# Projections taken once in f32 instead of three times in f32r, 1/sigma moved from x into the weights, and the attention output copied by VectorE

**Profile.** How to read it: one execution, slowest core, us unless ns; L and a number is a source line. 1 busy time by engine, 2 the same in 40 slices (tenths; PEclk the granted TensorE clock), 3 DMA queues, 4 the chain that set the end, 5 groups by cost and what they waited for, 6 DMA issues and landing times.

```text
span 855.9 us, 43193 instructions; the slowest of 8 cores (847.3 to 855.9 us)
## 1 busy us (share of the span) xinstructions
PE 727.2 (85%) x16600; PEld 598.2 (70%) x16600; DVE 709.2 (83%) x3304; ACT 699.7 (82%) x2658; POOL 636.5 (74%) x1706
## 2 busy tenths in 40 slices
PE   0000079999999899999999999999999999999996
PEld 0000067888878788888888788788888888888875
DVE  5677968888888788888888888788888888888884
ACT  0000018899899799999999999999999999999995
POOL 6150015766778688888988888888888888888883
PEclk9999999999999999999999999999999999999999
DMA  8999955224323232333233323332333233223101
GB/s 257 321 330 333 322 155 165 57 60 116 105 51 108 86 101 56 102 101 100 56 102 103 101 57 101 92 101 52 105 102 90 65 105 102 53 53 92 30 17 51
DMA packets 44588, 97.45 MB, mean 114 GB/s; under 512 B 10208, under 2 KB 29152, under 8 KB 41312
## 3 DMA queue, kind: packets, MB, share of 16 engines
q1 hardware_dynamic: 42528, 94.54, 37.6%
q10 hardware_dynamic: 1856, 0.15, 0.2%
HBM read 52.18 MB, written 8.39 MB: 71 GB/s over the span
## 4 chain that ended last, share of the span: by engine, by line
PE 80%; issue 9%; DMA 3%; ACT 2%; ACTq 2%; POOL 2%; DVE 1%; POOLq 0%; DVEq 0%
PE s_bank L399 19%; PE t_bank L419 17%; PE o_bank L447 15%; PE kq_bank L349 12%; PE th_bank L419 6%; PE v_bank L374 6%; PE y_bank L459 5%; ACTq L501 2%; DMA bias_raw<-pce_d 2%; ACT probs L543 1%; POOL bias_all L610 1%; DMA bias_raw<-bias_raw 1%; ACT pt_sb L551 1%; DVE probs L752 0%; DVE o_parts L772 0%
## 5 line engine op out<-in xcount | busy, mean ns | idle before, releaser
L649 POOL TENSOR_SCALAR probs<-probs,inv_sum 128x144 f32<-128x144 f32 x1024 | 374.7, 385 | 95.1 <-DVE inv_sum L761 95.1
L543 ACT ACTIVATE probs<-probs,minus_max 128x144 f32<-128x144 f32 x1024 | 410.0, 408 | 0.5 <-DVE minus_max L752 0.4
L752 DVE CUSTOM_DVE_ANT_0 probs<-s_bank,bias_all 128x144 f32<-128x144 f32 x1024 | 253.2, 302 | 69.1 <-PE s_bank L399 66.5
L638 POOL TENSOR_TENSOR q_diag<-q_all,head_mask 128x128 f32<-128x128 f32 x512 | 200.8, 423 | 22.7 <-ACT q_all L532 22.7
L419 PE MATMUL t_bank<-ident,probs 128*128 128x128 f32 x1024 | 209.9, 287 | 5.9 <-DVE pt_sb L768 2.5
L543 ACT ACTIVATION_READ_ACCUMULATOR probs<-probs,minus_max 128x1 f32 x1024 | 199.0, 194 | 0.0
L399 PE MATMUL s_bank<-k_all,q_diag 64*32 64x144 f32 x8192 | 187.2, 289 | 7.1 <-issue 3.1
L768 DVE COPY pt_sb<-t_bank 128x512 f32<-128x512 f32 x256 | 174.9, 683 | 3.2 <-PE t_bank L419 3.2
L419 PEld LDWEIGHTS t_bank<-ident,probs 128*128 128x128 f32 x1024 | 115.8, 141 | 64.4 <-issue 48.7
L551 ACT ACTIVATE pt_sb<-th_bank 64x512 f32<-64x512 f32 x256 | 151.0, 590 | 10.0 <-PE t_bank L419 8.3
L399 PEld LDWEIGHTS s_bank<-k_all,q_diag 64*32 64x32 f32 x8192 | 110.4, 106 | 51.0 <-issue 29.6
(11 more groups left out here) (57 smaller groups left out, 691.3 us busy)
## 6 DMA issues: line engine op xcount, KB each, us to landing
k_all<-x_image_d SPq DMA_DIRECT2D x64, 512.0 KB, 11.4
v_all<-v_stage SPq DMA_DIRECT2D x288, 64.0 KB, 2.1
v_all<-v_all SPq DMA_DIRECT2D x98, 128.0 KB, 2.5
x_band<-x_d SPq DMA_DIRECT2D x9, 1024.0 KB, 5.8
y_strip<-x_own_d SPq DMA_DIRECT2D x8, 1024.0 KB, 6.3
out_d<-y_strip SPq DMA_DIRECT2D x7, 1024.0 KB, 5.1
v_all<-v_all SPq DMA_DIRECT2D x14, 160.0 KB, 2.7
out_d<-y_strip SPq DMA_DIRECT2D x1, 768.0 KB, 3.9
```

Of the source, the lines that this page charges most:

```text
L543: nc.scalar.activation(w, w, ACT.Exp, bias=minus_max[:, J % 2, n:n + 1], scale=-1.0, accum_out=row_sum[:, J % 2, n:n + 1]).then_inc(exp_do ...
L638: ins = nc.gpsimd.tensor_tensor(q_diag[:, J % 2, g, r].rearrange("p i (h q) -> p h i q", h=2), q.unsqueeze(1).to_broadcast([PARTS, 2, 4, QB]),
L649: nc.gpsimd.tensor_scalar(w, w, inv_sum[:, J % 2, n:n + 1], 1.0, ALU.mult, ALU.mult).then_inc(normed, 1)
L752: nc.vector.tensor_tensor_reduce(out=window(J % 2, i, r), in0=s_bank[r][:, WIN_KEYS * (i % 2):WIN_KEYS * (i % 2 + 1)].rearrange("p (c k) - ...
```

**Old kernel.**

| | before |
|---|---|
| time, median of 3 runs | 858.67 us (855.85 to 919.23) |
| profiled execution, its own time | 857.73 us |
| span of the slowest core in it | 855.9 us (all cores 847.3 to 855.9) |
| granted TensorE clock, mean of a core | 0.994 to 1.000 |
| PE busy | 727.2 us (85%) |
| VectorE / ScalarE / GpSimd busy | 709.2 (83%) / 699.7 (82%) / 636.5 us (74%) |
| chain of waits | PE 80%, issue 9%, DMA 3%, the others 8% |

**Reference program.**

```python
xn = _gn(x)
proj = xn @ w_in.T + b_in                  # 128 -> 768: q, k, v
scores = einsum('bhvnqd,bhvnkd->bhvnqk', q, k) * scale - (bias + cut)
attn = softmax(scores)
out = einsum('bhvnqk,bhvnkd->bhvnqd', attn, v)
return x + (out @ w_out.T + b_out)
```

**Modification.** Five things change. The projections of x and of the attention output are one f32 matmul each instead of three of f32r. The input weights are multiplied once by 1/sigma (the K part by VectorE, Q and V by GpSimd), and TensorE reads x straight from the loaded band, so that the scaling and splitting of x on VectorE is gone. The attention output is copied once, by VectorE, and ScalarE no longer takes part. The splitting of the weights on GpSimd is gone. x has three band buffers instead of two; a buffer is now freed by the matmuls that read it, and the third band is loaded at step 4 instead of 11.

```diff
@@ -69,11 +69,11 @@
 WARM_UP, STAY_WARM = 40, 12
 AHEAD = 3
 EARLY = 2
+X_BANDS = 3
 
 
 def build(nc, x_image, x, x_own, w_in_t, b_in_c, w_out_t, b_out_c, pce, ident_d, group_avg_d, head_mask_d, edge_d, out):
     f32 = mybir.dt.float32
-    f32r = mybir.dt.float32r
     ACT = mybir.ActivationFunctionType
 
     ctx = ExitStack()
@@ -88,8 +88,8 @@
             return ctx.enter_context(nc.semaphore(name))
 
 
-        w_parts = sb("w_parts", [PARTS, 2, 3 * HD], f32r)
-        w_out_parts = sb("w_out_parts", [PARTS, 2, HG, CH], f32r)
+        w_scaled = sb("w_scaled", [PARTS, 3 * HD])
+        w_out = sb("w_out", [PARTS, HG, CH])
         b_in = sb("b_in", [PARTS, 3 * HG])
         b_out = sb("b_out", [PARTS, 1])
         ident = sb("ident", [PARTS, PARTS])
@@ -109,9 +109,8 @@
         bias_raw = sb("bias_raw", [PARTS, 2, WIN, WIN])
         bias_all = sb("bias_all", [PARTS, 2, 2, 3, WB, WB, QB])
 
-        x_band = sb("x_band", [PARTS, 2, PIECES, PIECE_TOKENS])
+        x_band = sb("x_band", [PARTS, X_BANDS, PIECES, PIECE_TOKENS])
         y_strip = sb("y_strip", [PARTS, 2, PAIRS, PAIR_TOKENS])
-        xh_parts = sb("xh_parts", [PARTS, 2, 2, PIECE_TOKENS], f32r)
 
 
         k_all = sb("k_all", [PARTS, HG, KCB, KB, QB])
@@ -123,7 +122,6 @@
 
         raw_weights = v_stage[:].rearrange("p s h c -> p (s h c)")
         w_in = raw_weights[:, 0:3 * HD]
-        w_out = raw_weights[:, 3 * HD:3 * HD + HG * CH].rearrange("p (g c) -> p g c", g=HG)
 
         stat_in = k_all[:].rearrange("p g c b k -> p (g c b k)")[:, 0:STAT_BUFS * STAT_ROWS * WIDTH].rearrange(
             "p (b n) -> p b n", b=STAT_BUFS)
@@ -141,7 +139,7 @@
 
 
         pt_sb = sb("pt_sb", [PARTS, 2 * PT_OWN + PT_SHARED, 2, HEADS, QB])
-        o_parts = sb("o_parts", [PARTS, 2, HG, PAIR_TOKENS], f32r)
+        o_sb = sb("o_sb", [PARTS, HG, PAIR_TOKENS])
 
         kq_bank, v_bank, o_bank, y_bank = pb("kq_bank"), pb("v_bank"), pb("o_bank"), pb("y_bank")
         s_bank = [pb("s_bank0"), pb("s_bank1")]
@@ -156,9 +154,10 @@
         mean_ready, mean_seen, bias_ready = sem("mean_ready"), sem("mean_seen"), sem("bias_ready")
         out_bias_made, out_bias_ready = sem("out_bias_made"), sem("out_bias_ready")
         cleared_pool = sem("cleared_pool")
-        x_loaded, y_loaded = [[sem(f"{name}{b}") for b in range(2)] for name in ("x_loaded", "y_loaded")]
+        x_loaded = [sem(f"x_loaded{b}") for b in range(X_BANDS)]
+        y_loaded = [sem(f"y_loaded{b}") for b in range(2)]
         y_stored = sem("y_stored")
-        xh_rounded, xh_split = sem("xh_rounded"), sem("xh_split")
+        q_scaled, k_scaled, v_scaled = sem("q_scaled"), sem("k_scaled"), sem("v_scaled")
         k_made, k_shifted, k_ready = sem("k_made"), sem("k_shifted"), sem("k_ready")
         q_made, q_biased, q_ready = sem("q_made"), sem("q_biased"), sem("q_ready")
         v_made, v_ready, v_shifted = sem("v_made"), sem("v_ready"), sem("v_shifted")
@@ -166,7 +165,7 @@
         s_made, biased, exp_done, inverted, normed = (
             sem("s_made"), sem("biased"), sem("exp_done"), sem("inverted"), sem("normed"))
         t_made, pt_act, pt_dve = sem("t_made"), sem("pt_act"), sem("pt_dve")
-        o_made, o_ready, o_split, y_made, y_ready = sem("o_made"), sem("o_ready"), sem("o_split"), sem("y_made"), sem("y_ready")
+        o_made, o_ready, y_made, y_ready = sem("o_made"), sem("o_ready"), sem("y_made"), sem("y_ready")
 
         N_CONST = 8
         N_BIAS = QB
@@ -235,9 +234,11 @@
 
             def load_band(b):
 
-                if b >= 2:
-                    sp.wait_ge(xh_split, at(piece_number(b - 2, PIECES - 1) + 1))
-                sp.dma_start(x_band[:, b % 2], x[:, b]).then_inc(x_loaded[b % 2], 16)
+                if b >= X_BANDS:
+                    last = piece_number(b - X_BANDS, PIECES - 1)
+                    sp.wait_ge(v_made, at(last + 1))
+                    sp.wait_ge(q_made, at(last + 1))
+                sp.dma_start(x_band[:, b % X_BANDS], x[:, b]).then_inc(x_loaded[b % X_BANDS], 16)
 
             def load_y(G):
 
@@ -278,7 +279,7 @@
                     sp.dma_start(v_all[to:to + CB_KEYS, tiles],
                                  v_all[to + CB_KEYS:to + 2 * CB_KEYS, tiles]).then_inc(v_shifted, 16)
 
-            consts = ((w_in, w_in_t), (w_out, w_out_t), (b_in[:], b_in_c), (b_out[:], b_out_c),
+            consts = ((w_in, w_in_t), (w_out[:], w_out_t), (b_in[:], b_in_c), (b_out[:], b_out_c),
                       (ident[:], ident_d), (group_avg[:], group_avg_d), (head_mask[:], head_mask_d), (edge_block[:], edge_d))
             for n in range(STAT_LOADS):
 
@@ -300,7 +301,7 @@
                     shift_v(J // 2 - 2)
                 if J in (0, 2):
                     load_y(J // 2)
-                if J == QUADS - 5:
+                if J == 4:
                     load_band(2)
                 if J in PIECE_AT:
                     place_v(PIECE_AT[J])
@@ -342,17 +343,15 @@
             mm.then_inc(mean_seen, 1)
 
 
-            PRODUCTS = ((0, 0), (0, 1), (1, 0))
-
             def project(bank, n, c0):
-                for m, (x_part, w_part) in enumerate(PRODUCTS):
-                    mm = nc.tensor.matmul(bank, w_parts[:, w_part, c0:c0 + PARTS], xh_parts[:, n % 2, x_part],
-                                          start=m == 0, stop=m == len(PRODUCTS) - 1)
-                return mm
+                b, k = band_and_piece(n)
+                return nc.tensor.matmul(bank, w_scaled[:, c0:c0 + PARTS], x_band[:, b % X_BANDS, k], start=True, stop=True)
 
             def project_k(n):
-
-                pe.wait_ge(xh_split, at(n + 1))
+                b, k = band_and_piece(n)
+                if n == 0:
+                    pe.wait_ge(k_scaled, 1)
+                pe.wait_ge(x_loaded[b % X_BANDS], at(16 * (b // X_BANDS + 1)))
                 pe.wait_ge(k_ready, at(n))
                 pe.wait_ge(q_biased, at(n))
                 for g in range(HG):
@@ -360,21 +359,22 @@
                 mm.then_inc(k_made, 1)
 
             def project_q(n):
-
+                if n == 0:
+                    pe.wait_ge(q_scaled, 1)
                 pe.wait_ge(k_ready if n >= AHEAD else q_biased, at(n + 1 if n >= AHEAD else n))
                 for g in range(HG):
                     mm = project(q_bank(n)[:, g * PIECE_TOKENS:(g + 1) * PIECE_TOKENS], n, g * PARTS)
                 mm.then_inc(q_made, 1)
 
             def project_v(n):
-
+                b, k = band_and_piece(n)
+                if n == 0:
+                    pe.wait_ge(v_scaled, 1)
                 pe.wait_ge(v_ready, at(n))
                 for half in range(2):
-                    for m, (x_part, w_part) in enumerate(PRODUCTS):
-                        mm = nc.tensor.matmul(
-                            v_bank[:, half * HD:(half + 1) * HD],
-                            xh_parts[:, n % 2, x_part, half * PARTS:(half + 1) * PARTS],
-                            w_parts[:, w_part, 2 * HD:], start=m == 0, stop=m == len(PRODUCTS) - 1)
+                    mm = nc.tensor.matmul(v_bank[:, half * HD:(half + 1) * HD],
+                                          x_band[:, b % X_BANDS, k, half * PARTS:(half + 1) * PARTS],
+                                          w_scaled[:, 2 * HD:], start=True, stop=True)
                 mm.then_inc(v_made, 1)
 
             def scores(J, side):
@@ -432,7 +432,7 @@
                     for n in (last - 1, last):
                         pe.wait_ge(v_placed[n % 2], at(16 * V_MOVES * (n // 2 + 1)))
 
-                    pe.wait_ge(o_split, at(J // 2))
+                    pe.wait_ge(o_ready, at(J // 2))
                 own, shared = pt_place(J, 0), pt_place(J + 1, 2)
 
 
@@ -451,13 +451,11 @@
 
             def project_out(J):
 
-                pe.wait_ge(o_split, at(J // 2 + 1))
+                pe.wait_ge(o_ready, at(J // 2 + 1))
 
                 pe.wait_ge(y_ready, at(J // 2))
-                for m, (o_part, w_part) in enumerate(PRODUCTS):
-                    for g in range(HG):
-                        mm = nc.tensor.matmul(y_bank[:, 0:PAIR_TOKENS], w_out_parts[:, w_part, g], o_parts[:, o_part, g],
-                                              start=m == 0 and g == 0, stop=m == len(PRODUCTS) - 1 and g == HG - 1)
+                for g in range(HG):
+                    mm = nc.tensor.matmul(y_bank[:, 0:PAIR_TOKENS], w_out[:, g], o_sb[:, g], start=g == 0, stop=g == HG - 1)
                 mm.then_inc(y_made, 1)
 
             def project_bias():
@@ -506,7 +504,7 @@
                 act.dma_start(bias_raw[to:to + 2 * QB, 1], bias_raw[src:src + 2 * QB, 0]).then_inc(bias_swapped, 16)
 
             act.wait_ge(loaded_const, 16 * N_CONST)
-            for produced in (k_ready, q_biased, exp_done, pt_act, o_ready):
+            for produced in (k_ready, q_biased, exp_done, pt_act):
                 act.sem_inc(produced, START)
 
             def keep_k(n):
@@ -553,21 +551,12 @@
                         th_bank[parts].rearrange("p (s c) -> p s c", s=2), ACT.Copy)
```

(63 more changed lines are left out.)

**Forecast.** The prediction took TensorE to bound the kernel: some 500 of 560 projections at 60 ns more each add 30 us to 858.67, summing to 889 us. It predicted 888 us, range 862 to 915.

**After the run.** Slower: a run takes 4.1% more time than it did.

| | before | after |
|---|---|---|
| time, median | 857.39 us (4 runs) | 891.62 us (890.16 to 893.64, 4 runs) |
| ratio | | 1.0407, 95% interval 1.0372 to 1.0442 |
| span of the slowest core in the profile | 855.9 us | 889.2 us |
| PE busy | 727.2 us (85%) | 762.2 us (86%) |
| VectorE / ScalarE / GpSimd busy | 709.2 / 699.7 / 636.5 us | 654.6 / 679.3 / 621.0 us |

The kernel became 4.1% slower: 34 us.

The account below looks back on a forecast made before the run.

Parts of the forecast that it names:

- The first step: Steady part: TensorE never rests, busy 119.31 of 120 us, so what one projection costs TensorE decides.
- The main cause: Projections on TensorE: one f32 matmul costs more than the three f32r it replaces, 465 ns against 405.
- The size of a projection: 256-column f32 projection on TensorE: estimated 465 ns, below an upper bound of 505 to 577 ns from other f32 work.
- 60 ns more on 500 projections: Projections where TensorE is the limit, some 500 of 560: 60 ns more each, 30 us in all.
- VectorE and ScalarE are off the path: VectorE loses two passes over x, ScalarE its output copy; neither is on the path, so relief buys nothing.
- The strongest way to the other side: f32 projection on TensorE costs 270 ns, TensorE drops below ScalarE, about 820 us; faster by over 2% had chance 0.13.
- The start: Start of the kernel, with scaled weights instead of a scaled piece: changes by about 1 us.
- The extra band buffer and the early load: Loading of x: the added buffer and earlier load remove no wait of weight.

**Why the prediction was right.**

It forecast 888 us, 30 us more than before, and the time is 891.62, 34 us more.

**The first step: TensorE is the limit, so the cost of a projection on TensorE decides.** Right. The kernel after has TensorE busy 120.00 of 120 us in the steady part. With each V projection issued twice, 144 more f32 projections made it 63.3 us longer, 440 ns each, where the trace shows 430 ns of TensorE.

**The main cause.** A projection of 256 columns in f32 costs TensorE more than three in f32r. From one group of transposes to the next, with four projections between them, TensorE takes 3.19 us instead of 2.90, that is 0.29 us more, some 73 ns a projection. The kernel before with only the projections of x in f32 took 880.57 us against 855.58, 25 us more; with only the output projection in f32 it took 860.36, 4.8 us more. Together they are 30 of the 34 us, and 0.52 of the 0.54 us by which a pair of steps grew in the steady part.

**The size of a projection.** The prediction put it at 465 ns for f32 against 405. It had no row for that: the products with V and the scores gave it only an upper bound, 505 to 577 ns, and 465 was a choice below. The plain cost is 430 ns (0.86 us for two), so 25 ns more and not 60. What filled the gap was not in the sum: by the recorded starts, 0.09 us more from the transposes to the first f32 projection, and 0.10 us more from the last one to the scores, once for each such group of four projections. Spread over four projections that is 48 ns each, and 25 + 48 are the 73 ns. The prediction's 60 ns more on 500 projections (30 us) came close because one term was too large and one was missing, and that is luck. Over all 560 projections the 34 us are 61 ns each. The Trainium skill says, in "FP8 and Floating Point Precision", section "TensorE Precision Notes", that true FP32 takes four passes through the array; an estimate by it, 4 x 256 columns at 2.4 GHz, is 427 ns. The trace agrees with that: 430 ns, at a granted clock of 1.00.

**VectorE and ScalarE are off the path, so their relief buys nothing.** Right for the kernel after: ScalarE is busy 110.43 and VectorE 92.27 of 120 us, and with the copy of the attention output given back to ScalarE it took 892.64 us, the same. As a statement on the kernel before it was too simple, as ScalarE was right behind TensorE there. With two of the three products left out there, TensorE's busy time fell from 119 to 101 of 120 us and the whole kernel only from 857.57 to 851.22 us; a pair of steps in the steady part did not get shorter at all, as ScalarE, at 118, now made up most of the chain of waits. And with both passes over the attention output on VectorE it took 886.97 us, 3.6% more, because TensorE waited 60 times, 30 us in all, for VectorE's copy of the transposes. So before, a relief of TensorE alone could pay little because ScalarE was as full. That a relief of ScalarE alone would pay nothing, TensorE being busy 119.31 of 120 us, is an argument; no run takes work from ScalarE alone. The change relieved ScalarE and loaded TensorE.

**The strongest way to the other side.** It said that if an f32 projection cost only 270 ns, the time would fall to about 820 us. The condition did not hold (430 ns). Whether 820 us was the right price stays open: with two of the three products left out, so 135 ns a projection, and ScalarE's copy still in place, the kernel took 851 us, so some 31 us more would have to come from taking that copy away (the prediction's 0.6 us in each of 64 pairs is 38 us). A kernel with both reliefs was not run.

**The start was to change by about 1 us.** From the first matmul on the mean to the first projection both kernels take 1.36 us; scaling the weights takes VectorE 0.35 us, as scaling the first piece did. Right that it is small. The extra band buffer and the early load were to remove no wait of weight, and TensorE had only 0.8 us of waits ahead of its K and Q projections to lose; it has none after.

What stays open: 4 to 5 us of the 34 that the two f32 parts alone don't give. The intervals of the three ratios together are about as wide, but the mean over the eight cores of the profiled executions shows it too: 36.2 us for the change against 5.2 and 25.4 for the parts. It is not the copy on VectorE, and it is not in one place. Against the sum of the two parts the first projection starts 1.8 us later, and 1.1 us more are lost in the first 15 steps, 1.4 in the next 16 and 1.3 in the 47 pairs. What makes it was not isolated; the scaled weights, the direct reads of the band and the third band were not run by themselves.

**What to carry to other kernels.**

Compare a matmul of one precision with several of another by the distance between the starts of groups, where TensorE is always busy, and take the whole stretch from one fixed point of the step to the next, the changes between kinds of work included: here one f32 matmul took 25 ns more than the three f32r it replaced, and the changes of kind around a group of four added 48 ns to each. Fewer instructions are not less time. When two engines are full at once, relieving one pays little (0.7% here for 19 of 120 us), and a change that relieves one and loads the other costs all that it loads. A busy share below 90% (VectorE's 103.79 of 120 us) doesn't mean that an engine with a fixed order can take more work for nothing: what stands behind the added instruction matters.

**What the hardware showed that I had not expected.**

- A 256-column f32 matmul on the full array takes 430 ns and is recorded as two of 215 ns; three f32r of the same size, each with its own weights, take 405 ns, 135 each. The Trainium skill gives, in "TensorE: Matmul & The Clock Gate", section "Wait — 56ns, not 53.3ns?", N / 2.4 GHz and about 2.5 ns from start to start of back-to-back matmuls; an estimate by it for 256 columns is 109 ns. The f32r matmuls here, with a weight load before each, are 26 ns above that (135 ns, at a granted clock of 1.00), and the measurement decides. What of the 26 ns is the weight load, no run here shows.
- At half of the clock the two precisions part further. The profiled core of the kernel after once stood for 2.3 us, that of before for 2.7 us, and behind each stall the granted clock was 0.50 (1.2 GHz) for a time. Two f32 projections then took 1.71 us from start to start (148.14 to 149.85), twice the 0.86 at a clock of 1.00, and a group of six f32r matmuls 1.41 us (286.94 to 288.35), 1.7 times its 0.81.
- Going from transposes to f32 projections took 0.09 us more, and from f32 projections to the scores, in tiles of 64x32, 0.10 us more, than with f32r groups in their place. With each V projection issued twice the second kept its size, so it is paid once for the group and not for each matmul.
- Taking away 19 of 120 us of TensorE's work changed the time by 0.7%, with ScalarE at 118 of 120 us.
